# Four attention layers on eight cores: the split of q and k placed five steps earlier, and turn 3's max tiles over 34 points

### Which function is being tuned?

```python
# layer 0: one head, group norm and silu ahead of it
out = silu(group_norm(x)); q, k, v = conv(out, Wq), conv(out, Wk), conv(out, Wv)
x = conv(softmax(q.T @ k * scale) @ v, Wo) + x
# layer 1: squeeze and excite, then four heads of 32 channels, then a gate
x = x * sigmoid(fc2(relu(fc1(mean(x))))) + x
o = attention(conv(x, wq), conv(x, wk), conv(x, wv), heads=4)
x = o * sigmoid(conv(o, gate_w)) + o
# layer 2: eight heads of 16 channels
x = x + attention(x @ Wq + bq, x @ Wk + bk, x @ Wv + bv, heads=8) @ Wo + bo
# layer 3: group norm, then eight heads of 16 channels
q, k, v = split(w_qkv @ group_norm(x) + b_qkv)
x = x + w_proj @ attention(q, k, v, heads=8) + b_proj
```

### What does the change do?

On ScalarE the high part of q is cast inside `project`, between the projections of q and k, for layers 1 to 3. On VectorE the cast of k's high part comes at the end of the projection, ahead of v in layer 1. GpSimd's rests and the transfers begin five steps earlier, and each entry of layers 1 to 3 is five steps shorter. In `LATE_POINTS` the max tiles of turn 4 are spread over the last 34 points of turn 3, where they were over 30; `LONE_FROM`, which is worked out from it, goes from 19 to 17, and so the single score buffer is used from tile 17 on.

```diff
@@ -142,8 +142,8 @@
 GATE_STEPS = 6
 QK_STEPS = 2 * 4
 V_STEPS = 2 * 2
-WIDE_STEPS = 10
-SPLIT_STEPS = 14
+WIDE_STEPS = 5
+SPLIT_STEPS = 9
 LAND_STEPS = [0, 13, 13, 13]
 
 
@@ -172,7 +172,7 @@
 CROWDED = 2 * SLOTS - 1
 
 
-LATE_POINTS = [0, 30, AHEAD, AHEAD]
+LATE_POINTS = [0, 34, AHEAD, AHEAD]
 
 STRIP_ENTRIES = set(range(2 * SLOTS + 1, TURNS)) | {"finish0"}
 
@@ -872,7 +872,7 @@
                 yield from idle(2)
                 sp.wait_ge(S["k_wide_low"], t["k_wide_low"].next())
                 stack_wide(k_wide[s], k[s][:, :], 1, "l")
-                yield from idle(WIDE_STEPS - 8)
+                yield from idle(WIDE_STEPS - 3)
 
             def stack(s, rows, name, part):
 
@@ -903,7 +903,7 @@
                 yield
                 sp.wait_ge(S["k_low"], t["k_low"].next())
                 stack(s, k_rows, "k", "l")
-                yield from idle(SPLIT_STEPS - 13)
+                yield from idle(SPLIT_STEPS - 8)
 
             def shift(s, layer, u):
 
@@ -961,17 +961,17 @@
                 if layer == 0:
                     yield from idle(ENTER_STEPS[0])
                 if layer == 1:
-                    yield from idle(MIX_STEPS + EXCITE_STEPS + QK_STEPS)
+                    yield from idle(MIX_STEPS + EXCITE_STEPS + QK_STEPS - 5)
                     yield from wide_rows(s)
                     yield from idle(LAND_STEPS[1])
                 if layer == 2:
-                    yield from idle(GATE_STEPS + QK_STEPS)
+                    yield from idle(GATE_STEPS + QK_STEPS - 5)
                     yield from rows(s, 2)
                     yield from idle(LAND_STEPS[2])
                     yield from max_of_first_unit(s, 2)
                 if layer == 3:
                     yield from finish_mix(s)
-                    yield from idle(NORM_STEPS + QK_STEPS)
+                    yield from idle(NORM_STEPS + QK_STEPS - 5)
                     yield from rows(s, 3)
                     yield from idle(LAND_STEPS[3])
                     yield from max_of_first_unit(s, 3)
@@ -1032,7 +1032,7 @@
                     pool.tensor_tensor(parts["l"][:, HALVES[1]], whole[s][:, HALVES[1]], parts["m"][:, HALVES[1]],
                                        ALU.subtract).then_inc(S[f"{name}_low"], 1)
                     yield from idle(2)
-                yield from idle(SPLIT_STEPS - 14)
+                yield from idle(SPLIT_STEPS - 9)
 
             def split_wide(s):
 
@@ -1069,17 +1069,17 @@
                     yield from norm(turn)
                     yield from idle(SILU_STEPS + QK_STEPS + V_STEPS)
                 if layer == 1:
-                    yield from idle(MIX_STEPS + EXCITE_STEPS + QK_STEPS)
+                    yield from idle(MIX_STEPS + EXCITE_STEPS + QK_STEPS - 5)
                     yield from split_wide(s)
                     yield from idle(LAND_STEPS[1])
                 if layer == 2:
-                    yield from idle(GATE_STEPS + QK_STEPS)
+                    yield from idle(GATE_STEPS + QK_STEPS - 5)
                     yield from split(s)
                     yield from idle(LAND_STEPS[2] + AHEAD)
                 if layer == 3:
                     yield from finish_mix(turn, s)
                     yield from norm(turn)
-                    yield from idle(QK_STEPS)
+                    yield from idle(QK_STEPS - 5)
                     yield from split(s)
                     yield from idle(LAND_STEPS[3] + AHEAD)
 
@@ -1131,6 +1131,13 @@
             def project(turn, s, layer):
 
                 for name in ("q", "k"):
+                    if name == "k" and layer:
+                        yield from idle(1)
+                        high = q_high if layer == 1 else qp["h"]
+                        act.wait_ge(S["beside_taken"], taken.value(USE[turn, "q1"]))
+                        act.activation(high[:, HALVES[0]], q[s][:, HALVES[0]], ACT.Copy)
+                        yield
+                        act.activation(high[:, HALVES[1]], q[s][:, HALVES[1]], ACT.Copy).then_inc(S["q_wide_high" if layer == 1 else "q_high"], 1)
                     dst = q[s] if name == "q" else k[s]
                     scaled = (name, layer) == ("q", 1)
                     for i, half in enumerate(HALVES):
@@ -1138,7 +1145,7 @@
                         act.activation(dst[:, half], beside_at[turn, f"{name}{i}"][:, :], ACT.Identity,
                                        bias=b["q1s" if scaled else f"{name}{layer}"],
                                        scale=SCALE[1] if scaled else 1.0).then_inc(S["beside_taken"], 1)
-                        yield from idle(2)
+                        yield from idle(2 if layer == 0 or name == "k" or i == 0 else 0)
 
             def take_v(turn, s, layer, i):
 
@@ -1153,31 +1160,16 @@
                     act.activation(v_pad[s][:, chunks, :, 0:16], beside_at[turn, f"v{i}"][:, :].rearrange("p (c h d) -> p c h d", c=4, d=16),
                                    ACT.Copy).then_inc(S["beside_taken"], 1)
 
-            def split_wide(turn, s):
-
-                act.wait_ge(S["beside_taken"], taken.value(USE[turn, "q1"]))
-                act.activation(q_high[:, HALVES[0]], q[s][:, HALVES[0]], ACT.Copy)
-                yield
-                act.activation(q_high[:, HALVES[1]], q[s][:, HALVES[1]], ACT.Copy).then_inc(S["q_wide_high"], 1)
-                yield from idle(WIDE_STEPS - 1)
-
             def split(turn, s, layer):
 
                 take_v(turn, s, layer, 0)
-
-                act.wait_ge(S["beside_taken"], taken.value(USE[turn, "q1"]))
-                act.activation(qp["h"][:, HALVES[0]], q[s][:, HALVES[0]], ACT.Copy)
-                yield
-                act.activation(qp["h"][:, HALVES[1]], q[s][:, HALVES[1]], ACT.Copy).then_inc(S["q_high"], 1)
-                yield
-                take_v(turn, s, layer, 1)
-                yield from idle(4)
-
                 act.wait_ge(S["q_rest"], t["q_rest"].next())
                 act.activation(qp["m"][:, HALVES[0]], q[s][:, HALVES[0]], ACT.Copy)
                 yield
                 act.activation(qp["m"][:, HALVES[1]], q[s][:, HALVES[1]], ACT.Copy).then_inc(S["q_middle"], 1)
-                yield from idle(SPLIT_STEPS - 7)
+                yield
+                take_v(turn, s, layer, 1)
+                yield from idle(SPLIT_STEPS - 2)
 
             def spread_inverse(key, s, count):
 
@@ -1229,8 +1221,7 @@
                     act.activation(xn[:, :], xs[s][:, :], ACT.Identity, scale=gain[:, :]).then_inc(S["xn_ready"], 1)
                     yield from idle(EXCITE_STEPS - SCALE_AT)
                     yield from project(turn, s, 1)
-                    yield from split_wide(turn, s)
-                    yield from idle(LAND_STEPS[1])
+                    yield from idle(WIDE_STEPS + LAND_STEPS[1])
                 if layer == 2:
 
                     for i, half in enumerate(HALVES):
@@ -1380,26 +1371,23 @@
 
             def split_wide(turn, s):
 
-                for i in range(2):
-                    yield
-                    take_v(turn, s, i)
-                    yield from idle(2 - i)
-
                 vec.wait_ge(S["beside_taken"], taken.value(USE[turn, "k1"]))
                 vec.tensor_copy(k_high[:, :], k[s][:, :]).then_inc(S["k_wide_high"], 1)
+                yield from idle(2)
+                for i in range(2):
+                    take_v(turn, s, i)
+                    yield from idle(2)
                 yield from idle(WIDE_STEPS - 5)
 
             def split(turn, s, layer):
-
-                yield from idle(5)
 
                 vec.wait_ge(S["beside_taken"], taken.value(USE[turn, "k1"]))
                 vec.tensor_copy(kp["h"][:, :], k[s][:, :]).then_inc(S["k_high"], 1)
-                yield from idle(6)
+                yield from idle(4)
 
                 vec.wait_ge(S["k_rest"], t["k_rest"].next())
                 vec.tensor_copy(kp["m"][:, :], k[s][:, :]).then_inc(S["k_middle"], 1)
-                yield from idle(SPLIT_STEPS - 11)
+                yield from idle(SPLIT_STEPS - 3)
 
             def invert():
 
@@ -1542,7 +1530,7 @@
                     vec.wait_ge(S["beside_taken"], taken.value(USE[turn, "fc2"]))
                     vec.tensor_scalar(gain[:, :], squash[:, :], 0.5, 1.5, ALU.mult, ALU.add).then_inc(S["gain_ready"], 1)
                     yield from idle(EXCITE_STEPS - GAIN_AT)
-                    yield from idle(QK_STEPS)
+                    yield from idle(QK_STEPS - 1)
                     yield from split_wide(turn, s)
                     yield from idle(LAND_STEPS[1])
                 if layer == 2:
```

### Where does the old version spend its time?

How to read it: one execution, slowest core, us unless ns; L and a number is a source line. 1 busy time by engine, 2 the same in 40 slices (tenths; PEclk the granted TensorE clock), 3 DMA queues, 4 the chain that set the end, 5 groups by cost and what they waited for, 6 DMA issues and landing times.

```text
span 658.8 us, 15230 instructions; the slowest of 8 cores (653.4 to 658.8 us)
## 1 busy us (share of the span) xinstructions
PE 592.8 (90%) x6529; PEld 247.2 (38%) x6529; DVE 500.8 (76%) x915; ACT 424.2 (64%) x546; POOL 75.9 (12%) x82
## 2 busy tenths in 40 slices
PE   5889899887877778999999999999999999999996
PEld 4545455342332222453343334343334333343322
DVE  3463455678686995889999887999987999999571
ACT  3465455577793334787777668777757776677582
POOL 3000030021060000022000303200301400002000
PEclk9999999698996777999999999999999999999999
DMA  5000042015071000025000002600000800000000
GB/s 161 0 1 0 1 164 92 0 65 191 1 159 36 1 1 1 2 69 130 2 2 5 5 1 56 141 3 4 5 1 11 185 2 2 7 3 2 14 20 33
DMA packets 12551, 26.08 MB, mean 40 GB/s; under 512 B 2980, under 2 KB 3236, under 8 KB 12356
## 3 DMA queue, kind: packets, MB, share of 16 engines
q1 hardware_dynamic: 12196, 25.04, 14.1%
q10 hardware_dynamic: 288, 0.08, 0.1%
HBM read 2.65 MB, written 1.05 MB: 6 GB/s over the span
## 4 chain that ended last, share of the span: by engine, by line
PE 67%; DVE 16%; issue 7%; ACT 5%; POOL 3%; DMA 2%; ACTq 0%; DVEq 0%; POOLq 0%
PE side_ps L435 19%; PE mix_ps L710 14%; PE score_ps L435 14%; DVE row_max L1464 8%; PE mix_ps L681 4%; PE side_ps L440 4%; DVE probs L1597 2%; PE score_ps L646 2%; PE score_ps L642 2%; PE mix_ps L699 2%; PE side_ps L699 2%; ACT probs L1288 2%; PE side_ps L671 1%; DMA k_wide<-k_low 1%; ACT probs L1282 1%
## 5 line engine op out<-in xcount | busy, mean ns | idle before, releaser
L1464 DVE TENSOR_REDUCE row_max<-side_ps 128x1 f32<-128x512 f32 x489 | 306.9, 681 | 40.2 <-PE side_ps L435 36.9
L1288 ACT ACTIVATE probs<-score_ps 128x1024 f32<-128x1024 f32 x256 | 249.6, 1021 | 88.2 <-PE score_ps L435 87.8
L435 PE MATMUL side_ps<-k_wide,q_wide 96*32 96x512 bf16 x1956 | 195.1, 387 | 12.0 <-DVE row_max L1464 6.3
L435 PE MATMUL score_ps<-q_wide,k_wide 98*32 98x512 bf16 x2048 | 178.7, 380 | 3.1 <-ACT probs L1288 2.8
L1282 ACT ACTIVATE probs<-probs,row_shift 128x1024 f32<-128x1024 f32 x80 | 91.5, 1145 | 69.6 <-DVE probs L1597 69.5
L710 PE MATMUL mix_ps<-probs,v_pad 128*32 128x512 f32 x1024 | 132.5, 592 | 0.8 <-ACT probs L1288 0.8
L1597 DVE TENSOR_SCALAR_CACHE_REDUCE probs<-score_ps 128x1024 f32<-128x1024 f32 x80 | 96.4, 1217 | 32.9 <-PE score_ps L646 20.5
L435 PEld LDWEIGHTS side_ps<-k_wide,q_wide 96*32 96x32 bf16 x1956 | 53.3, 96 | 115.9 <-DVE row_max L1464 50.2
L435 PEld LDWEIGHTS score_ps<-q_wide,k_wide 98*32 98x32 bf16 x2048 | 56.6, 97 | 81.6 <-issue 34.2
L646 PE MATMUL score_ps<-k_wide,q_wide 128*128 128x512 f32 x128 | 56.8, 532 | 18.5 <-DVE probs L1597 18.5
L646 PEld LDWEIGHTS score_ps<-k_wide,q_wide 128*128 128x128 f32 x128 | 23.5, 213 | 49.4 <-DVE probs L1597 36.8
(11 more groups left out here) (159 smaller groups left out, 449.8 us busy)
## 6 DMA issues: line engine op xcount, KB each, us to landing
q_wide<-q_high SPq DMA_DIRECT2D x20, 256.0 KB
k_wide<-k_high SPq DMA_DIRECT2D x20, 256.0 KB
q_wide<-q_high SPq DMA_DIRECT2D x4, 512.0 KB
k_wide<-k_high SPq DMA_DIRECT2D x4, 512.0 KB
q_wide<-q SPq DMA_DIRECT2D x4, 512.0 KB
k_wide<-k SPq DMA_DIRECT2D x4, 512.0 KB
weights_sb<-weights SPq DMA_DIRECT2D x1, 1168.0 KB, 10.0
x_in<-x SPq DMA_DIRECT2D x2, 512.0 KB, 5.8
```

What stands on the lines that cost most here:

```text
L435: ins = pe.matmul(tile[rows, :], left[:, rows], right, start=start, stop=stop, tile_position=(0, 32 * strip))
L1288: act.activation(probs[:, n % RING, :], score_ps[n % 2][:, :], ACT.Exp, scale=SCALE[layer]).then_inc(S["probs_ready"], 1)
L1464: vec.tensor_reduce(row_max[s][:, i:i + 1], tile[:, :], AX.X, ALU.max).then_inc(S["max_taken"], 1)
```

### How long did it take before?

| what | before |
|---|---|
| median of 3 runs | 660.63 us (658.37 to 711.61) |
| the profiled execution | 660.55 us |
| its span on the slowest core | 658.8 us |
| spans of the 8 cores | 653.4 to 658.8 us |
| PE busy | 592.8 us (90%) |
| DVE busy | 500.8 us (76%) |
| ACT busy | 424.2 us (64%) |
| POOL busy | 75.9 us (12%) |
| the chain that ended last | PE 67%, DVE 16%, issue 7%, ACT 5%, POOL 3%, DMA 2% |

### What was expected?

The prediction saw little slack on VectorE or TensorE in turn 3's late stretch. From 660.6 us it took 0.4, 0.2 and a few tenths for smoother spreading, giving 659.8 us, range 655.5 to 664.

### Faster or slower?

Run time went up by 0.88%.

The changed kernel is slower: its time is 1.0088 times that of the kernel before, with a 95% interval of 1.0054 to 1.0122. The median of its seven runs is 672.82 us (663.61 to 697.14). In some runs of either kernel the cores of one die ran at a lower granted clock and took some per cent longer, and the ratio leaves those runs out. Of the four runs of the changed kernel that it keeps three took 663.6 to 663.7 us; in the fourth, of 672.82 us, two cores had a granted clock of 0.93 where the others had 0.96 to 0.97. The profiled execution took 663.61 us (660.55 before), and its slowest core 661.8 us (658.8 before).

What follows compares the result with a forecast made beforehand.

Steps and rivals of the forecast that it cites:

- Four points fewer in the thin stretch: Turn 3 ahead of its first max tile: four points fewer, at 0.715 us a point, save 2.9 us.
- Two more minimum passes in the dense stretch: Turn 3 from its first max tile on: two more passes of 1.22 us cost 2.4 us, if VectorE sets the pace.
- The wait of 2.8 us for k's rows: TensorE, where turn 3's max tiles begin: transfers and max tiles both move earlier, so the wait mostly stays; 0.2 us gained.
- Nothing counted in the other turns: Entries of the later turns: the same transfers come earlier, but no wait for them is listed, so nothing was counted.
- The rival: Turn 3's dense stretch: paced per point, four points cost 7.8 us against 2.9 saved, about 665 us; no separate chance given.

### Why was the prediction wrong?

The forecast was 659.8 us, a little faster than 660.6; the kernel became slower by 0.9%, or by 0.6% (3.7 us) without the one run in which two cores had a low clock. The main cause is turn 3's max tiles over 34 points. That one constant, put into the kernel before, made it slower by 0.9% (ratio 1.0094, interval 1.0065 to 1.0123): turn 3 grew by 3.5 us and the end by 1.7 us. The moved casts and transfers without it took 1.0015 (0.9993 to 1.0036), no difference that can be told from none.

The costs do not simply add. The changed kernel with five idle steps more in the entry of layer 1 is level with the one before as well (1.0013), although turn 3 (89.1 us) and the end (12.7 us) are as long in it as in the changed one or longer. It gets the time back in turn 1 (45.1 us, where the changed kernel took 46.8) and in turn 2 (59.4 us, where it took 61.2), the latter at the full clock on six cores. That is a gain elsewhere and no sign that the 34 points are free.

**Four points fewer in the thin stretch (turn 3 up to its first max tile), priced at 2.9 us: this step failed.** With the splits moved, it took 27.67 us with 30 points and 27.80 us with 34; with the splits where they were, 28.22 us with 30 and 28.25 us with 34. On cores with the same clock of 0.88 in the stretch four points took 0.8 us off, from 28.9 or 29.0 us to 28.1 or 28.2 us. At the full clock it took 25.6 us with 30 points and GpSimd's rests shortened and 26.7 us with 34, so that even there the points were worth at most 1.1 us.

The price was 0.715 us a point, from two reciprocals 5.72 us apart. It took the spacing of points for what leaving one out saves. The entry's steps stay when points go, and in the kernel before the first max tile came at the end of a chain of such steps: GpSimd's rests, then a transfer of 6.58 us that TensorE waited 2.8 us for. ScalarE's busy time in the stretch fell from 26.4 to 23.7 us with the points, and the stretch only from 28.2 to 27.8 us. In the changed kernel the chain goes on through the entry: VectorE stood 2.62 us for ScalarE's k with a ready score tile behind that wait, TensorE 2.16 us for VectorE, and TensorE's granted clock fell, to 0.94 over the stretch on the slowest core against 0.99 before, with the mix at 1.93 us and not 1.06. Between cores of one run that differ in that clock alone, it is worth 1.1 us (26.71 against 27.79 us, with 34 points) and 1.6 us (25.58 against 27.22 us, with 30 and GpSimd's rests shortened). Undoing half of VectorE's wait for k did not help (27.94 us), and 3.4 us less work on GpSimd gave 0.45 us (27.22 us), so neither of these sets the length by itself. Which step of the entry's chain does is not shown.

The Trainium skill, in "TensorE: Matmul & The Clock Gate", section "Architectural detail: the array is 16× 32×32, not 1× 128×128", says that ScalarE and VectorE take their instructions strictly in order. The trace agrees: VectorE's minimum pass, whose scores had been written, starts only behind the cast that waited 2.62 us for ScalarE.

**Two more minimum passes in the dense stretch (from there to turn 4), priced at 2.4 us: too low, and close by luck.** From the first max tile to turn 4 the stretch went from 58.47 to 60.55 us, 2.1 us more, and VectorE's busy time in it grew by the priced amount, from 46.8 to 49.2 us. But 0.85 of the 2.1 us came with the moved splits alone (59.32 us), the 34 points alone cost 3.5 us (62.01 us), and TensorE's clock was higher in this stretch than before, 0.75 to 0.78 against 0.71 to 0.72 on six of the eight cores. At nearly the same mean clock over the whole of turn 3, 0.82 to 0.83, that turn took 84.8 us before, 88.0 to 88.4 us in the changed kernel and 88.2 us with the 34 points alone. What the sum left out is TensorE's own wait for the minimum passes: in the dense stretch it was 8.9 to 9.6 us on all cores of the two kernels with 30 late points, and 10.9 to 13.4 us on all cores of the six with 34. The constant also puts two more score tiles on the single buffer (from tile 17 on and not 19). No run separates that from the two passes.

**The wait of 2.8 us for k's rows "mostly stays": wrong.** It went altogether, also with the 34 points alone. With the splits moved and 30 late points the stretch gained 0.45 us by it in the median (28.25 to 27.80 us), and 1.5 us on the one core that kept the full clock (26.7 us). A wait that ends a chain is not a price: taking it away shows what lies just beneath it.

**Nothing counted in the other turns: wrong.** Turn 1 went from 44.9 to 46.8 us, 0.7 us of it on account of a lower clock on five cores. The entry of layer 1 has 44 steps over the same 56 points instead of 49, so each early step falls later between the attention's own work; VectorE's residual and mean now come behind the scaling of a probability tile, and TensorE waited 2.35 us for `pooled`. With five idle steps put back at the end of the entry, turn 1 took 45.1 us. Turn 2's fall from 62.8 to 61.2 us is not the change's doing: cores with the same granted clock agree within 0.6 us in both kernels (60.2 and 59.6 us at 1.00, 63.0 and 62.9 us at 0.95), and the medians differ because more cores kept the higher clock.

**The end: not thought of.** From the start of the last exponential the kernel took 12.6 us and not 11.1. Nothing there was edited. The granted clock fell while the last short matmuls ran, and did so ahead of the end in all eight cores of the changed kernel and in none of the kernel before. Ten matmuls that nothing reads, put into TensorE's last waits, kept the clock up and brought the 32 small matmuls from 1.94 back to 1.08 us. The 34 points do not force this: with k's cast three steps later, also with 34 points, the end took 11.1 us. What it goes with is the time from the clock's last rise in turn 3 to the last exponential. It was 391.3 to 391.5 us before, and 391.7 to 392.5 us in the changed kernel; over all kernels without the filling, every core between 391.7 and 392.6 us had the long end and every other core the short one. A shift of about a microsecond or less decided 1.5 us, which is bad luck as far as this change goes. Why the clock falls just there is not shown.

**The rival, that the dense stretch is paced by the point and costs 7.8 us: not borne out in size.** It grew by 2.1 us, with the 34 points alone by 3.5 us. But its reason, that both engines and the lower clock hold this stretch and not VectorE's work alone, is nearer to the traces than the 2.4 us of the sum.

Two things stay open. The dense stretch costs 3.5 us more with the 34 points alone and 2.1 us more with the splits moved too; no run isolates why. And the sum by turns (2.1 - 0.6 + 1.9 - 1.6 - 0.3 + 1.5 = 3.0 us) stands beside a difference of 3.4 us in the median span, as medians of cores do not add.

### What carries over to other kernels?

The spacing of steps is not what leaving one out saves. Before pricing fewer points, follow the chain that ends the stretch: if it runs through steps that stay, here casts, rests and a transfer, fewer points only pack them tighter. An engine whose busy time falls while the stretch stays was not what set it. In a schedule that spreads steps evenly over points, shortening the list moves every step ahead of the cut as well: pad the end of the list if only the moved part is to move. Compare a stretch between cores with the same granted clock; the medians hid half of turn 3's loss. And where TensorE's work is broken by waits, a small shift upstream can put the end of the kernel at the low clock though nobody edited it, so the end belongs in the comparison.

### What did the runs show of the hardware?

The same program differs from core to core by the clock alone. Turn 2 of the kernel before, core 6 and then core 0:

```profile
112.38:172.57 60.19, 50.19 (x242) 21.17 (x240) 43.67 (x88) 44.65 (x76) 8.20 (x12) 1.00 0.20 70
```

```profile
108.87:173.95 65.08, 55.45 (x242) 22.86 (x240) 43.93 (x88) 44.73 (x77) 8.20 (x12) 0.90 0.19 65
```

VectorE, ScalarE and GpSimd did the same work; at a mean clock of 0.90 and not 1.00 the turn took 4.9 us longer. Core 1 of the changed kernel took 59.6 us at 1.00, core 2 62.9 us at 0.95. Turn 2 was 1.6 us shorter in the median of the changed kernel, and that is less than this spread between cores.

The clock at the kernel's end goes with where the end falls. Over 56 cores, eight each of the seven kernels without filling, the time from the clock's last rise in turn 3 to the start of the last exponential was 390.8 to 393.5 us. On the 18 cores up to 391.6 us and the 11 from 392.8 us on, the end took 11.1 to 11.2 us; on the 27 between 391.7 and 392.6 us the clock fell 3.4 to 4.2 us behind the last exponential, and the end took 12.45 to 14.19 us. With matmuls filled into the last waits, six cores lay in that same range (391.7 to 392.5 us), kept the clock for 10 us or more, and took 12.0 us.

A cast of 128 x 1024 on VectorE took 0.68 to 0.69 us where no GpSimd subtraction ran beside it, in both kernels. In turn 3 of the kernel before it took 0.87 us on the slowest core, where a subtraction began while it ran. In the changed kernel it began just behind the start of one subtraction (of 1.18 us), ran into the next, and took 1.64 us. The subtraction that begins while the cast runs takes longer itself, 1.62 us in the changed kernel (1.63 us before) and not the usual 1.16:

```profile
188.50 1.62 POOL L1032 TENSOR_TENSOR q_low<-q,q_high 128x512 bf16<-128x512 f32 x1
```

The Trainium skill, in "GPSIMD Engine Reference", section "1. Specifications", says that the two engines share their interfaces to SBUF and contend when VectorE runs in a mode with two ports or reads two SBUF inputs. The trace agrees in so far as an instruction of either engine became longer where they overlapped; no run here shows which mode the cast ran in.
